# More filler matmuls at the start, one-instruction masking on VectorE, weight roundings on GpSimd, and new orders on five engines

### What is the reference?

```python
# x: (128, 32, 256); cond: (128, 256); per sequence 32 tokens, 16 heads of 16
scale, shift = split(cond @ W_emb + b_emb)
xn = rms_norm(x) * g_norm * (1 + scale) + shift
q, k, v = heads(xn @ W_qkv)
o = softmax(rms_norm(q) * g_q @ (rms_norm(k) * g_k).T / 4) @ v
h = o + o @ W_out

r = rms_norm(h)                        # the second layer
q, k, v = heads(ln1 * r @ Wq.T), heads(ln1 * r @ Wk.T), heads(ln1 * r @ Wv.T)
attn = softmax(causal(q @ k.T / 4)) @ v @ Wo.T
mod = 0.1 * tanh(attn @ A)
gate = silu(ln2 * r @ W_in.T + mod * (ln2 * r @ A) @ B)
mlp = (gate * (ln2 * r @ W_up.T)) @ W_down.T
return x + h + mlp
```

### What was edited?

Three filler groups are added (fourteen of three matmuls each in place of eleven), and fillers now also stand between the embedding and the first turns. The masked values and the masked keys of the second attention have a form for VectorE that is one instruction; the lists use it for the values of block 0. `b_k_out` and `r_norm` become one step each in place of four and two. GpSimd takes the `hi` roundings of up0, up1, in0, in1, down0 and b0, and one of the shifts. ScalarE loads its square root table ahead of its three loads. The order of loads on SyncE is another, and all engines' lists are ordered anew. The diff, with the lists cut:

```diff
--- before.py
+++ after.py
@@ -80,59 +80,60 @@
 SP_ORDER = [
-    ("load", "emb"), ("load", "x0a"), ("load", "w_qk0"), ("load", "w_qk1"), ("load", "qka"), ("load", "up1"),
-    ("load", "w_v"), ("load", "wo_a"), ("load", "in1"), ("load", "up0"), ("load", "wv"), ("load", "wout"),
-    ("load", "down0"), ("load", "b0"), ("load", "in0"), ("b_move", 0), ("load", "down1"), ("b_move", 1),
+    ("load", "emb"), ("load", "x0a"), ("load", "w_qk0"), ("load", "w_qk1"), ("load", "wout"), ("load", "qka"),
+    ("load", "wv"), ("load", "wo_a"), ("load", "w_v"), ("load", "up1"), ("load", "in1"), ("load", "in0"),
+    ("load", "up0"), ("load", "b0"), ("load", "down0"), ("b_move", 0), ("load", "down1"), ("b_move", 1),
     ("f_store1", 0), ("f_store0", 0), ("f_store0", 1), ("f_store1", 1),
 ]
 PE_ORDER = [
-    ("warm", 0), ("warm", 3), ("warm", 5), ("warm", 6), ("warm", 100), ("warm", 101), ("warm", 102), ("warm", 103),
-    ("warm", 105), ("emb_shift", 0), ("emb_scale", 0), ("x_turn1", 0), ("x_turn0", 0), ("warm", 106), ("warm", 117),
-    ("a_qk0", 0), ("x_turn0", 1), ("a_qk1", 0), ("x_turn1", 1), ("a_qk0", 1), ("a_qk1", 1), ("a_turn0", 0), ("m_mm", 0),
-    ("a_turn1", 0), ("a_v", 0), ("a_turn0", 1), ("a_turn1", 1), ("a_scores0", 0), ("a_scores1", 0), ("a_scores0", 1),
...
+    ("warm", 0), ("warm", 1), ("warm", 2), ("warm", 3), ("warm", 4), ("warm", 5), ("warm", 6), ("warm", 7), ("warm", 8),
+    ("warm", 9), ("emb_scale", 0), ("emb_shift", 0), ("warm", 10), ("warm", 11), ("x_turn1", 0), ("x_turn0", 0),
+    ("warm", 12), ("warm", 13), ("a_qk1", 0), ("x_turn0", 1), ("a_qk0", 0), ("x_turn1", 1), ("a_qk0", 1),
+    ("a_turn1", 0), ("a_qk1", 1), ("a_turn0", 0), ("a_v", 0), ("m_mm", 0), ("a_turn0", 1), ("a_scores0", 0),
...
 ACT_ORDER = [
-    ("load", "x0b"), ("load", "consts"), ("load", "x1"), ("sqrt_table", 0), ("x_root1", 0), ("x_root0", 0),
-    ("x_root0", 1), ("x_root1", 1), ("a_square0", 0), ("hi", "qka0"), ("a_square1", 0), ("weigh", "up1"),
...
-    ("m_out", 1), ("f_hi3", 0), ("f_tanh0", 1), ("f_tanh1", 1), ("f_tanh2", 1), ("f_hi0", 1), ("f_tanh3", 1),
+    ("sqrt_table", 0), ("load", "x0b"), ("load", "consts"), ("load", "x1"), ("x_root1", 0), ("x_root0", 0),
+    ("x_root0", 1), ("x_root1", 1), ("a_square1", 0), ("hi", "qka1"), ("a_root1", 0), ("a_square0", 0), ("hi", "qka0"),
+    ("a_root0", 0), ("a_square0", 1), ("weigh", "up1"), ("a_root0", 1), ("a_square1", 1), ("a_heads0", 0),
+    ("a_root1", 1), ("exp_table", 0), ("a_heads0", 1), ("a_heads1", 1), ("a_exp1", 0), ("a_exp0", 0), ("a_v_out", 1),
...
 DVE_ORDER = [
-    ("x_norm1", 0), ("masks", 0), ("cols", 0), ("x_norm0", 0), ("shift_cols", 0), ("scale_cols", 0), ("x_scale0", 0),
-    ("x_shift0", 0), ("x_scale1", 0), ("x_shift1", 0), ("x_norm0", 1), ("x_scale0", 1), ("x_norm1", 1), ("a_sum0", 0),
-    ("x_scale1", 1), ("a_sum1", 0), ("g_col", 0), ("head_masks", 0), ("a_scale0", 0), ("a_sum0", 1), ("a_scale1", 0),
-    ("a_scale0", 1), ("a_sum1", 1), ("lo", "qka0"), ("a_scale1", 1), ("lo", "qka1"), ("a_heads1", 1), ("v_ones", 0),
...
+    ("x_scale0", 0), ("g_col", 0), ("x_norm0", 1), ("x_norm1", 1), ("masks", 0), ("x_scale0", 1), ("a_sum1", 0),
+    ("x_scale1", 1), ("a_scale1", 0), ("a_sum0", 0), ("head_masks", 0), ("a_scale0", 0), ("a_sum0", 1), ("a_heads1", 0),
+    ("a_sum1", 1), ("a_scale0", 1), ("a_scale1", 1), ("a_v_out", 0), ("a_max1", 0), ("mblk", 0), ("a_max0", 0),
+    ("lo", "qka0"), ("a_flip1", 0), ("a_flip0", 0), ("own", 0), ("a_max0", 1), ("a_out0", 0), ("a_back0", 0),
+    ("a_out1", 0), ("a_back1", 0), ("a_max1", 1), ("v2_lo", 0), ("a_flip0", 1), ("lo", "qka1"), ("a_flip1", 1),
...
 POOL_ORDER = [
-    ("eps", 0), ("warm_zero", 0), ("half", 0), ("mt_zero", 0), ("x_shift0", 1), ("x_shift1", 1), ("r_rms", 0),
-    ("lo", "up0"), ("r_rms", 1), ("lo", "up1"), ("lo", "in0"), ("b_weigh1", 0), ("b_weigh0", 0), ("hi", "down1"),
-    ("f_lo0", 0), ("f_lo1", 0), ("lo", "down0"), ("b_weigh1", 1), ("b_weigh0", 1), ("f_lo3", 0), ("lo", "down1"),
-    ("f_lo2", 0), ("f_lo0", 1), ("f_lo1", 1), ("f_lo2", 1),
+    ("eps", 0), ("warm_zero", 0), ("half", 0), ("x_shift0", 0), ("v_ones", 0), ("x_shift0", 1), ("x_shift1", 1),
+    ("hi", "up1"), ("r_rms", 0), ("hi", "up0"), ("lo", "up0"), ("hi", "in1"), ("r_rms", 1), ("hi", "down0"),
+    ("hi", "in0"), ("lo", "in0"), ("b_weigh1", 0), ("mt_zero", 0), ("hi", "b0"), ("f_hi0", 0), ("f_lo1", 0),
+    ("lo", "down1"), ("f_lo3", 0), ("f_hi1", 1), ("f_lo2", 1),
 ]
 
@@ -410,13 +411,16 @@
             elif name == "a_v_out":
                 after(eng, "a_v", n)
                 eng.wait_ge(once["g_col"], 1)
-                for b in range(4):
-                    ins = scaled(eng, vx[n][:, :, :, b, 0:HD].rearrange("p t h d -> p (t h) d"),
-                                 X[n][:, :].rearrange("p (u d) -> p u d", d=HD), blocks[:, b:b + 1])
+                values = X[n][:, :].rearrange("p (u d) -> p u d", d=HD)
+                if eng is nc.vector:
+                    ins = eng.tensor_tensor(vx[n][:, :, :, :, 0:HD].rearrange("p t h b d -> p (t h) b d"),
+                                            values.unsqueeze(2).to_broadcast([P, TB * H, 4, HD]),
+                                            blocks[:, :].unsqueeze(1).unsqueeze(3).to_broadcast([P, TB * H, 4, HD]), ALU.mult)
+                else:
+                    for b in range(4):
+                        ins = scaled(eng, vx[n][:, :, :, b, 0:HD].rearrange("p t h d -> p (t h) d"), values, blocks[:, b:b + 1])
                 ins.then_inc(done[name][n], 1)
             elif name[:7] == "a_heads":
-
-
                 after(eng, f"a_turn{t}", n)
                 eng.wait_ge(once["head_masks"], 1)
                 if n == 1:
@@ -432,21 +436,31 @@
                     for h in range(4):
                         ins = scaled(eng, k1p[n][:, t, :, :, h, :].rearrange("p m b s -> p (m b) s"), keys,
                                      kmask[:, 4 + h:5 + h])
+                ins.then_inc(done[f"a_heads{t}"][n], 1)
+            elif name == "r_norm":
+                after(eng, "r_rms", n)
+                for t in range(TB):
+                    ins = scaled(eng, tok[n][:, t, :], Bk[n][:, 0, t * D:(t + 1) * D], rr[n][:, t:t + 1])
                 ins.then_inc(done[name][n], 1)
-            elif name[:6] == "r_norm":
-                after(eng, "r_rms", n)
-                scaled(eng, tok[n][:, t, :], Bk[n][:, 0, t * D:(t + 1) * D], rr[n][:, t:t + 1]).then_inc(done["r_norm"][n], 1)
             elif name == "r_hi":
                 after(eng, "r_turn", n)
                 scaled(eng, uh[n][:, :, :], by_k(X[n])).then_inc(done[name][n], 1)
             elif name == "b_q_out":
                 after(eng, "b_q", n)
                 scaled(eng, qT[n][:, :], Bk[n][:, 0, :]).then_inc(done[name][n], 1)
-            elif name[:7] == "b_k_out":
+            elif name == "b_k_out":
                 eng.wait_ge(once["head_masks"], 1)
                 after(eng, "b_k", n)
-                scaled(eng, k2p[n][:, :, :, :, t, :].rearrange("p m t b s -> p (m t b) s"),
-                       Bk[n][:, 1, :].rearrange("p (c s) -> p c s", s=S), kmask[:, t:t + 1]).then_inc(done["b_k_out"][n], 1)
+                keys = Bk[n][:, 1, :].rearrange("p (c s) -> p c s", s=S)
+                if eng is nc.vector:
+                    ins = eng.tensor_tensor(k2p[n][:, :, :, :, :, :].rearrange("p m t b h s -> p (m t b) h s"),
+                                            keys.unsqueeze(2).to_broadcast([P, 16, 4, S]),
+                                            kmask[:, 0:4].unsqueeze(1).unsqueeze(3).to_broadcast([P, 16, 4, S]), ALU.mult)
+                else:
+                    for h in range(4):
+                        ins = scaled(eng, k2p[n][:, :, :, :, h, :].rearrange("p m t b s -> p (m t b) s"), keys,
+                                     kmask[:, h:h + 1])
+                ins.then_inc(done[name][n], 1)
             elif name[:7] == "b_v_out":
                 after(eng, f"b_v{t}", n)
                 scaled(eng, vs2[n][:, :, t, :], X[n][:, R:R + D].rearrange("p (u r) -> p u r", u=4))
@@ -655,7 +669,7 @@
                     mm.then_inc(done[name][n], 1)
                 elif name == "r_turn":
                     after(pe, "a_out0", n, 2)
-                    after(pe, "r_norm", n, TB)
+                    after(pe, "r_norm", n)
                     for t in range(TB):
                         for k in range(KT):
                             mm = pe.transpose(X[n][:, k * BLOCK + t * P:k * BLOCK + (t + 1) * P],
@@ -685,7 +699,7 @@
                 elif name in ("b_scores0", "b_scores1"):
                     first = int(name[-1])
                     after(pe, "b_q_out", n)
-                    after(pe, "b_k_out", n, 4)
+                    after(pe, "b_k_out", n)
                     if first == 0:
                         pe.wait_ge(once["masks"], 1)
                         for bank in range(2):
@@ -961,7 +975,7 @@
```

(19 more changed lines are left out.)

### Where does the old version spend its time?

How to read it: one execution, slowest core, us unless ns; L and a number is a source line. 1 busy time by engine, 2 the same in 40 slices (tenths; PEclk the granted TensorE clock), 3 DMA queues, 4 the chain that set the end, 5 groups by cost and what they waited for, 6 DMA issues and landing times.

```text
span 99.6 us, 2611 instructions; the slowest of 8 cores (96.1 to 99.6 us)
## 1 busy us (share of the span) xinstructions
PE 90.2 (91%) x1049; PEld 74.8 (75%) x1049; DVE 60.3 (61%) x136; ACT 52.1 (52%) x115; POOL 30.6 (31%) x32
## 2 busy tenths in 40 slices
PE   5978999999779994899899979999999999999990
PEld 4646634458448772699579768999999999999980
DVE  0006834999999987992473738692994024554541
ACT  1406066899989998979999801524400323320000
POOL 3000002200000003553089904058760494405500
PEclk9998557999999999999999999999999999999999
DMA  0989999720051000029031361121100000030003
GB/s 15 233 197 267 331 270 278 266 95 0 13 147 64 7 0 7 0 31 334 3 110 26 67 196 35 47 78 45 48 0 7 0 0 7 0 105 0 0 0 105
DMA packets 6394, 8.55 MB, mean 86 GB/s; under 512 B 656, under 2 KB 4880, under 8 KB 6384
## 3 DMA queue, kind: packets, MB, share of 16 engines
q1 hardware_dynamic: 5824, 7.92, 26.1%
q10 hardware_dynamic: 560, 0.49, 2.6%
HBM read 7.35 MB, written 1.05 MB: 84 GB/s over the span
## 4 chain that ended last, share of the span: by engine, by line
PE 57%; DVE 15%; DMA 11%; ACT 6%; issue 3%; SPq 3%; POOL 2%; DVEq 0%; ACTq 0%; POOLq 0%
PE b_banks L538 11%; PE gate_up_banks L538 10%; DMA xa<-in_x 7%; PE down_bank L776 6%; PE x_bank L776 6%; PE a_banks L592 4%; SPq L513 3%; DVE tok L387 2%; DMA kept<-vs 2%; DVE ss L936 2%; DVE qk L944 2%; PE b_banks L525 2%; DVE wqkv_lo L370 2%; DMA vj<-kept 2%; PE a_banks L525 2%
## 5 line engine op out<-in xcount | busy, mean ns | idle before, releaser
L359 POOL TENSOR_TENSOR gl<-gu,gh 128x512 fp32r<-128x512 f32 x7 | 9.0, 1293 | 15.2 <-ACT gh L384 11.1
L561 PE MATMUL gate_up_banks<-warm_in 128*128 128x256 bf16 x33 | 6.9, 396 | 1.1 <-POOL minus_half L349 1.1
L985 DVE SCALAR_TENSOR_TENSOR th<-th,gate_up_banks 128x512 f32<-128x512 f32 x4 | 2.7, 686 | 7.6 <-ACT th L839 7.6
L320 POOL TENSOR_SCALAR ssr<-ssr 128x2 f32<-128x2 f32 x2 | 0.7, 367 | 20.4 <-ACT z L828 20.4
L561 PEld LDWEIGHTS gate_up_banks<-warm_in 128*128 128x128 bf16 x33 | 4.6, 142 | 2.8 <-POOL minus_half L349 1.1
L368 POOL TENSOR_TENSOR wup_lo<-stage,wup_hi 128x1024 fp32r<-128x1024 f32 x2 | 4.9, 2458 | 5.5 <-ACT wup_hi L384 5.5
L839 ACT ACTIVATE th<-gate_up_banks 128x512 f32<-128x512 f32 x4 | 2.4, 599 | 7.9 <-PE gate_up_banks L756 6.4
L333 POOL TENSOR_TENSOR xm<-xm,shiftT 128x256 f32<-128x256 f32 x2 | 1.2, 616 | 16.7 <-DVE xm L929 16.7
L862 DVE STREAM_TRANSPOSE pT<-z 128x512 f32<-128x512 f32 x8 | 5.6, 701 | 0.8 <-POOL z L337 0.6
L407 DVE RECIPROCAL rrx<-root_x 128x1 f32<-128x1 f32 x4 | 0.6, 160 | 8.8 <-ACT root_x L803 8.8
L384 ACT ACTIVATE kp<-a_banks,kmask 128x256 f32<-128x256 f32 (+1 forms) x12 | 5.8, 555 | 0.0
(11 more groups left out here) (241 smaller groups left out, 321.2 us busy)
## 6 DMA issues: line engine op xcount, KB each, us to landing
stage<-in_w_upT SPq DMA_DIRECT2D x2, 512.0 KB, 13.0
stage<-in_w_downT SPq DMA_DIRECT2D x2, 512.0 KB, 4.2
kp<-in_emb_in SPq DMA_DIRECT2D x1, 528.0 KB, 6.4
stage<-in_qka SPq DMA_DIRECT2D x1, 528.0 KB, 11.0
wqk<-in_w_qkv SPq DMA_DIRECT2D x2, 256.0 KB, 8.9
gu<-in_w_inT SPq DMA_DIRECT2D x1, 512.0 KB, 13.3
th<-in_w_inT SPq DMA_DIRECT2D x1, 512.0 KB, 4.3
kept<-vs SPq DMA_DIRECT2D x2, 256.0 KB, 2.2
```

What stands on the lines that cost most here:

```text
L359: eng.tensor_tensor(gl[:, c % 2], gu[:, c % 2], raw(gh[:, c % 2]), ALU.subtract).then_inc(f_lo[c % 2], 1)
L561: pe.matmul(GUb[:, 0, 0:256], warm_in[:, 0:P], warm_in[:, :], start=True, stop=True)
L985: dve.scalar_tensor_tensor(out=whole, in0=whole, scalar=1.0, in1=Gb[c % 2], op0=ALU.add, op1=ALU.mult).then_inc(f_half, 1)
```

### How fast was the old version?

| what | before |
|---|---|
| time, median of 3 runs (range) | 101.01 us (101.01 to 102.13) |
| the profiled execution's own time | 101.37 us |
| its span on the slowest core (core 0) | 99.6 us |
| spans of cores 0 to 7 | 99.6, 98.6, 96.1, 99.4, 97.3, 99.2, 98.1, 97.2 us |
| mean granted clock of cores 0 to 7 | 0.966, 0.983, 1.0, 0.966, 0.982, 0.983, 0.983, 1.0 |
| busy on core 0 | TensorE 90.2, VectorE 60.3, ScalarE 52.1, GpSimd 30.6 us |
| TensorE busy, core 0, 0 to 5 / 5 to 10 us | 3.88 / 3.83 us |
| TensorE busy, core 0, 25 to 30 / 35 to 40 / 50 to 60 us | 3.71 / 3.50 / 9.30 us |
| VectorE busy, core 0, 20 to 25 / 25 to 30 / 30 to 35 us | 4.90 / 4.97 / 4.72 us |

### What was predicted before the run?

TensorE was taken as full behind about 60 us, with gains possible only before, where the clock falls. Terms -2 - 0.7 + 0.3 + 0.3 + 0.2 = -1.9 us gave 99.1 us, range 96.8 to 101.4.

### Did it help?

Run time went down by 1.2%.

| what | before | after |
|---|---|---|
| time, median (range) | 101.06 us (101.01 to 102.13, 4 runs) | 99.94 us (99.14 to 100.13, 4 runs) |
| ratio of after to before, 95% interval | | 0.988 (0.984 to 0.992) |
| the profiled execution's own time | 101.37 us | 99.14 us |
| its span on the slowest core | 99.6 us (core 0) | 97.1 us (core 6) |
| spans of cores 0 to 7, after | | 94.9, 96.3, 96.1, 96.1, 96.3, 96.0, 97.1, 95.8 us |

The kernel is 1.1 us faster, 1.2%. The profiled execution is the fastest of after's four; the pair 101.06 and 99.94 us counts. The last row averages all eight cores of every run, which a single late core moves less than it moves the time.

What follows compares the result with a forecast made beforehand.

Steps and rivals of the forecast that it cites:

- The fillers: Before 60 us, in TensorE's early gaps: new fillers prevent the clock's fall, gaining 2 us on the slowest cores.
- at the full one they should take about half: First queries and keys: four fp32 multiplications, 3.62 us of the chain at low clock, should take about half at full clock.
- The cost of the fillers: New fillers stand where TensorE waits for data, so they cost little themselves, perhaps 0.3 us.
- The roundings on GpSimd: Up-weight rounding, 1.11 us of ScalarE's chain, and three more go to GpSimd; 0.7 us gained, as TensorE is 93% busy behind.
- The masked values on VectorE: Block 0's masked values leave ScalarE, costing full VectorE about 2.4 us; query and key low parts leave; net 0.3 us lost.
- ScalarE's table load ahead of its loads: At the start, ScalarE loads its table ahead of its three loads, which may cost 0.2 us.
- The way to a loss that the prediction named: Late constants and x leave a TensorE gap, clock falls, VectorE's 2.4 us delays first maxima: 101.5 us; slower had chance 0.08.

### Why was the prediction right in direction and range, and wrong in its terms?

The main cause of the measured 1.1 us is a move that the prediction did not price: the scaling of block 1 by its root went from ScalarE to VectorE. Before, it stood between the first and the second of block 0's four masked copies of the keys: 0.84 us of work, and up to 0.18 us of wait for GpSimd's root. With this one move, the kernel before took 101.50 us against 102.28 us on the same chip, and the mean of cores 0 to 3 fell from 97.43 to 96.43 us; the whole change lowers the mean core by 1.17 us (97.53 to 96.36 us). On all eight cores block 0's second scores then begin 7.64 us behind the turn of its norm, as in the kernel after, where before has 8.39 us. With only this undone, the kernel after took 103.06 us, 0.8 us more than before on the same chip; ScalarE then waited 1.55 us for the later root on one core, with all four keys behind it. The rest of the change comes out near zero as a sum, but not piece by piece: some parts gain, some give back, and the gain also needs the low parts of the query and key weights out of the way (below). The new order of loads, and steps that changed engine or place beside these, were not tried apart.

**The fillers, forecast at -2 us: nothing.** The prediction took the fall of the granted clock to 0.50 at 10 to 14 us on core 0 for the reason why that core ended 3.5 us behind core 2. The fillers did what was forecast to the clock. With them alone in the kernel before, no profiled core shows the early fall, and the time is 100.96 us against 100.99 us (ratio 1.0005, interval 0.9965 to 1.0045); with the kernel after and the old fillers the time is 99.59 us, no higher than the 99.94 us with the new ones. The step that failed is "at the full one they should take about half", taken as time gained at the end. The first queries and keys did take half (1.98 us on core 0 after, where the chain of before has 3.62 us), but then TensorE waits: in the kernel before with the new fillers it is busy for 3.0 of 4 us between 10 and 14 us. Comparing core 0 with core 2 compared two cores whose data had come at different times, 7.36 and 5.10 us for the first part of the input; with the new fillers in the kernel before, a core whose clock never fell and whose input came at 7.00 us still spanned 98.9 us. The fall is not free for the core that has it: from block 1's input to the first product with the output weights core 0 before took 23.15 us, and cores at the full clock whose input came about as late took 21.40 us. That it is no gain in the time is what the runs show; where each part of it goes back is shown only in part. And on one core in eight the clock now falls later: at 40 to 44 us in that kernel, at 24 to 28 us after. The Trainium skill, "TensorE: Matmul & The Clock Gate", Part 1, names two levels set by how busy TensorE was, 1.2 and 2.4 GHz. The trace agrees in the levels: before and after, the granted clock is 0.50 or 1.00 wherever it is settled, and core 6 after was busy for 2.59 of 4.00 us from 20 to 24 us before it fell. By that rule fewer falls should be time won in the matmuls; the rows show them shorter, and the end no earlier.

**The cost of the fillers, forecast at +0.3 us:** no run takes it apart from their gain; only the sum of the two, 0 us, is measured. They do not only stand where TensorE waits: on core 0 after, the two new groups between the embedding and the first turns take 0.82 us, and VectorE waits 0.57 us for the turn behind them.

**The roundings on GpSimd, forecast at -0.7 us: a loss where only they are moved.** In the kernel before they made the time 0.9% longer (ratio 1.009, interval 1.003 to 1.015). ScalarE was relieved of 1.1 us a piece, but GpSimd works its list in order, and block 1's root stood behind two roundings and a subtraction. The stretch from the turn of block 0's norm to that of block 1 grew from 5.91 to 6.60 us on the undisturbed cores. After has the same, 6.64 us, but there the keys of block 0 no longer stand behind the scaling that waits for this root. The step that failed is that it asked only what ScalarE's piece of the chain was worth, and not what would wait behind it on GpSimd. That is not to say that they could go back: with the four put back on ScalarE beside their multiplications the kernel after took 103.23 us, since they then stood ahead of the squares of block 1's norm. After's order leans on the move of the roundings; that move does not pay by itself.

**The masked values on VectorE, forecast at 2.4 us, net +0.3 us: the instruction was right (2.28 us), the net was too dear.** From block 1's input to the first product with the output weights the kernel gained 0.9 us in the mean of the cores, and as much on cores at the full clock whose input came late (21.4 us before, 20.4 to 20.6 us after). The low parts of the query and key weights make the room for it: with these alone put back in after, that stretch took 22.0 to 23.3 us and not 20.4 to 20.6 us on cores whose input came at the same time, and the mean of cores 0 to 3 stood at 97.47 us, no better than before's 97.43 us. The prediction named this trade, but the stretch came out with the other sign; other steps in it were ordered anew too, so the 0.9 us is the stretch's and not this trade's alone. Whether the removal of the low parts helps without the values on VectorE was not tried.

**ScalarE's table load ahead of its loads, forecast at +0.2 us:** the first load of x goes out at 0.87 us and no longer at 0.72 us. The table load ends at 2.0 us, and the transfers go out beside it. No run separates its worth.

**What the prediction left out** is also a price: the load of half the up weights now comes behind others, and ScalarE waits for it in its list. On core 6 that was 1.95 us at 19.3 us, with TensorE idle behind it. With the step moved behind the keys the time was 99.77 us, within the spread of after's own runs (99.14 to 100.13 us), so its 1.2 us cost about as much elsewhere.

So 99.94 us lies in the forecast range and 0.8 us above the forecast of 99.1 us, and the direction is right, yet not for its reason: all of the forecast gain, 2.7 us, stood on the fillers and the roundings, which brought nothing alone, and about 1 us came from a move without a term. That the time fell into the range is luck as far as the mechanism goes. The way to a loss that the prediction named, a clock that falls early as before and late first maxima, did not come about.

### What carries over to other kernels?

Where an engine works a list in order, ask of every step what waits behind it, not only what it costs: 0.84 us of scaling ahead of the keys of another block was worth more than 4.3 us of roundings, because TensorE's next scores stood behind it. Terms of a sum can also depend on each other: the roundings delay the root, and that costs less once no keys wait behind it. A low clock costs most where its engine is what ends the stretch; look whether the same engine, at the full clock, would idle there, and compare cores only if their data came at the same time. Before a gain is put down to one part of a change, run that part alone in the old kernel and undone in the new one: for the roundings the first said 0.6 us lost and the second about 3 us gained.

### What did the runs show of the hardware?

GpSimd and VectorE held each other up when both worked in SBUF. On core 0 after, GpSimd's rounding of 128x1024 took 2.05 us, and 1.04 us elsewhere in the same trace; VectorE's subtraction of the same size took 1.60 us, and 1.22 us elsewhere. GpSimd's timeline first, then VectorE's.

```profile
36.89 2.38 POOL L369 TENSOR_TENSOR wup_lo<-stage,wup_hi 128x1024 fp32r<-128x1024 f32 x1
39.21 2.05 POOL L387 CAST win_hi<-gu 128x1024 fp32r<-128x1024 f32 x1
...
45.32 1.04 POOL L387 CAST win_hi<-th 128x1024 fp32r<-128x1024 f32 x1
```

```profile
38.75 1.60 DVE L369 TENSOR_TENSOR wup_lo<-stage,wup_hi 128x1024 fp32r<-128x1024 f32 x1
...
43.26 1.22 DVE L369 TENSOR_TENSOR win_lo<-gu,win_hi 128x1024 fp32r<-128x1024 f32 x1
```

VectorE's subtraction starts while GpSimd still subtracts, and GpSimd's rounding starts beside it and takes twice its time. The Trainium skill, "SBUF — State Buffer", section "Who interferes with whom", says that a VectorE instruction with two SBUF inputs contends with a GpSimd instruction that reads SBUF; it calls the shared ports an exclusive lock, and which one blocks a matter of issue order. The trace agrees with such a lock within 0.14 us: 39.27 us (the end of GpSimd's subtraction) and 1.22 us more make 40.49 us, near the 40.35 us at which VectorE ended, and 1.04 us behind that is 41.39 us, near the 41.26 us at which the rounding ended.

The fillers removed most falls of the clock, but those that are left come later, and the time stayed. Over the timed runs 5.4 cores of eight had a mean clock below 0.99 before and 1.5 with the new fillers alone, and the slowest core's span was 99.2 us in the median of both. After it was 2.0 of eight, and with the old fillers in the kernel after 4.5, at slowest spans of 97.95 and 97.6 us in the median.
